# Routed down projection of a mixture-of-experts kernel: hidden rows as stationary operand instead of the weights

**Profile.** One profiled execution on the slowest core, in us unless ns is written; L12 is line 12 of the kernel. 1 busy time (PEld: TensorE's weight loads), 2 busy tenths in 40 slices (PEclk: granted clock), 3 DMA queues, 4 the chain that ended last, 5 costly groups with the idle time before them and its releaser, 6 DMA issues.

```text
span 619.1 us, 17774 instructions
## 1 busy us (share of the span) xinstructions
PE 486.8 (79%) x4413; PEld 365.8 (59%) x4414; DVE 462.7 (75%) x1649; ACT 447.3 (72%) x960; POOL 322.8 (52%) x336
## 2 busy tenths in 40 slices
PE   1476666677665663599879999999999999997993
PEld 0354444555454542267657777777777777784773
DVE  6378888888878875496557777777777777774896
ACT  2375566665556664568579899999999999997881
POOL 4023677777776777683005555555555555555000
PEclk9779677777777775699999999999999999999998
DMA  6511222222222511102113232323222322221998
GB/s 174 162 27 37 76 62 65 68 64 68 69 83 82 149 45 47 36 31 69 35 36 86 69 85 68 85 68 85 68 83 71 84 70 81 73 64 50 273 296 235
DMA packets 76013, 53.92 MB, mean 87 GB/s; under 512 B 15554, under 2 KB 69067, under 8 KB 75988
## 3 DMA queue, kind: packets, MB, share of 16 engines
q1 hardware_dynamic: 67012, 34.57, 21.8%
q0 software_dynamic: 8976, 19.04, 8.8%
HBM read 29.30 MB, written 24.28 MB: 87 GB/s over the span
## 4 chain that ended last, share of the span: by engine, by line
PE 43%; POOL 21%; issue 14%; DVE 9%; DMA 6%; ACT 4%; SPq 2%; DVEq 0%; POOLq 0%; ACTq 0%
POOL expert_rows L457 16%; PE bank L1239 6%; PE bank L1217 5%; PE bank L1241 5%; PE bank L1240 5%; PE bank L1219 5%; PE bank L1218 5%; PE bank L1228 5%; POOL rstd L469 4%; PE bank L1207 3%; DMA w_f<-w 3%; DMA w_f<-expert_results 2%; DVE is_rel L938 1%; DVE acc L1039 1%; POOL var_eps L467 1%
## 5 line engine op out<-in xcount | busy, mean ns | idle before, releaser
L497 POOL DMA_INDIRECT expert_results<-xn,yid x144 | 142.0, 986 | 142.0 <-DVE xn L1026 119.1
L457 POOL DMA_INDIRECT expert_rows<-rowbuf,pos x128 | 134.9, 1054 | 59.7 <-issue 36.2
L619 ACT ACTIVATE axT<-bank,bias_t 128x256 f32<-128x256 f32 x288 | 119.4, 465 | 18.8 <-PE bank L1219 12.8
L1076 PE MATMUL bank<-axT,xnT 128*64 128x128 f32 (+1 forms) x768 | 61.8, 318 | 25.4 <-ACT axT L533 25.4
L1217 PE MATMUL bank<-xth,w_h 128*128 128x256 f16 x288 | 78.6, 273 | 1.2 <-DVE xtl L1015 0.9
L1219 PE MATMUL bank<-xth,w_l 128*128 128x256 f16 x288 | 78.5, 273 | 0.0
L1218 PE MATMUL bank<-xtl,w_h 128*128 128x256 f16 x288 | 78.5, 273 | 0.0
L519 ACT ACTIVATE rowbuf<-acc,shift,rstd 128x256 f32 (+1 forms) x64 | 33.2, 590 | 56.9 <-DVE shift L798 37.3
L1001 DVE SCALAR_TENSOR_TENSOR is_rel<-axT,is_rel 128x512 f16<-128x512 f32 x72 | 50.0, 694 | 32.2 <-ACT is_rel L627 32.2
L1076 PEld LDWEIGHTS bank<-axT,xnT 128*64 128x64 f32 x768 | 49.3, 172 | 39.0 <-issue 19.5
L1001 DVE SCALAR_TENSOR_TENSOR hid_parts<-axT,hid_parts 128x512 f16<-128x512 f32 x72 | 49.9, 692 | 27.1 <-ACT hid_parts L627 27.1
(11 more groups left out here) (180 smaller groups left out, 1385.7 us busy)
## 6 DMA issues: line engine op xcount, KB each, us to landing
xt<-expert_rows SPq DMA_DIRECT2D x72, 130.0 KB, 2.3
w_f<-expert_results SPq DMA_DIRECT2D x16, 512.0 KB, 5.5
acc<-x SPq DMA_DIRECT2D x16, 256.0 KB, 3.0
out<-acc SPq DMA_DIRECT2D x8, 512.0 KB, 3.9
w_f<-w SPq DMA_DIRECT2D x1, 2304.0 KB, 16.4
expert_results<-xn,yid POOLq DMA_INDIRECT x144
adj_sb<-adj SPq DMA_DIRECT2D x16, 128.0 KB, 2.3
expert_rows<-rowbuf,pos POOLq DMA_INDIRECT x128, 2.3
```

Source lines behind the costliest of these rows:

```text
L457: nc.gpsimd.indirect_dma_start(out=rows_dram[:, :], out_offset=bass.IndirectOffsetOnAxis(ap=pos[:, c, t, j:j + 1], axis=0), in_=rowbuf[:, ...
L497: nc.gpsimd.indirect_dma_start(out=results_dram[:, :], out_offset=bass.IndirectOffsetOnAxis(ap=yid[:, c, h:h + 1], axis=0), in_=yt[:, c, h ...
L619: last = nc.scalar.activation(hid[:, f, RB * c:RB * (c + 1)], bank[:, 2 * c + f // 2, RB * (f % 2):RB * (f % 2 + 1)], ACT.Gelu, bias=bias_ ...
L1076: MM(out_ps, xnT[:, c, n * NODES:(n + 1) * NODES], axT[:, rels[0]:rels[-1] + 1, n * NODES:(n + 1) * NODES], start=(n < 2), stop=False, ski ...
```

**Starting point.**

| | before |
|---|---|
| time, median of 3 | 621.66 us |
| profiled execution's own span | 619.1 us |
| busy over the span: PE, DVE, ACT, POOL | 79%, 75%, 72%, 52% |
| chain that ended last: PE, POOL, issue, DVE | 43%, 21%, 14%, 9% |
| same, lines L1217 to L1219; L1239 to L1241; L1228; L1207 | 5% each; 5 to 6% each; 5%; 3% |
| routed stage, 350 to 450 us, busy: PE, DVE, ACT, POOL | 97.95, 75.88, 92.39, 56.93 us |
| same, granted TensorE clock | 1.00 |
| row transposes L1207, two per tile, first and last start | 311.0 and 553.0 us |
| bias preparation L731 on VectorE (128x128) | 163 ns, at 15.3 us |

**Computes.**

```python
x = x + gnn(layernorm(x), adj)                      # x: 8192 tokens x 128
z = layernorm(x)
shared = gelu(z @ W1s + b1s) @ W2s + b2s            # 128 -> 512 -> 128
rw = softmax(z @ Wr); topw, topi = top_k(rw, 2); topw /= sum(topw)
mask = sum(one_hot(topi, 8) * topw[..., None])
h = gelu(einsum('bsd,edf->bsef', z, W1p) + b1p)
priv = einsum('bsef,efd->bsed', h, W2p) + b2p
x = x + shared + einsum('bsed,bse->bsd', priv, mask)
```

**Patch.** Each 128-row block of gelu outputs is now the stationary operand and the weights of W2 move, 128 columns at a time, as in the shared down projection; the result has tokens on partitions. The bias of the expert is added by a matmul that opens the accumulation (ones against a two-row high and low bias table, padded with zeros to 128 rows). The transposes back, their wait, the ScalarE copy with bias, and the yT buffer go. VectorE scales and gates straight from the first 256 columns of the bank. The bias table is prepared for all nine experts, and GpSimd clears it at the start.

```diff
@@ -99,10 +99,9 @@
         w2_l = sb("w2_l", [P, E + 1, FC, D], F16)
         b1_f = sb("b1_f", [P, (E + 1) * FC], F32)
         b1_rows = sb("b1_rows", [E + 1, F], F32)
-        b2_in = sb("b2_in", [E + 1, D], F32)
-        b2_f = sb("b2_f", [P, D], F32)
+        b2_f = sb("b2_f", [2, (E + 1) * D], F32)
         xn = sb("xn", [P, 2, TPG, D], F32)
-        b2_rows = sb("b2_rows", [P, D], F16)
+        b2_rows = sb("b2_rows", [P, E + 1, D], F16)
         b2_ones = sb("b2_ones", [P, P], F16)
         tri = sb("tri", [P, P], BF16)
         ones = sb("ones", [P, P], BF16)
...
@@ -443,6 +438,7 @@
             nc.gpsimd.memset(padrows[:, :, :], 0.0).then_inc(s_prep, 1)
             nc.gpsimd.memset(diag[:, :, :, :], 0.0).then_inc(s_prep, 1)
             nc.gpsimd.memset(minus_half[:, :, :], -0.5).then_inc(s_prep, 1)
+            nc.gpsimd.memset(b2_rows[:, :, :], 0.0).then_inc(s_prep, 1)
             def fill(k, c, i):
 
                 if i is None or i >= 2:
...
@@ -626,17 +622,9 @@
                         act.wait_ge(s_hid, 2 * t + f // 2 + 1)
                         nc.scalar.activation(parts[c][:, 0, f - 1:f + 1, 0:RB], hid[:, f - 1:f + 1, RB * c:RB * (c + 1)],
                                              ACT.Copy, scale=HS).then_inc(s_high, 1)
-                if has(i, -1, RTILES):
-
-                    o = 1 - c
-                    if i is None or i >= 3:
-                        act.wait_ge(s_back, t - 2)
-                    act.wait_ge(s_down, t)
-                    nc.scalar.activation(yT[:, o, :], bank[:, 4 + o, 0:RB], ACT.Identity, bias=bias_t[:, FC, bass.ds(t - 1, 1)],
-                                         scale=UNSCALE2).then_inc(s_yT, 1)
 
             act.wait_ge(s_sh_down, 2 * HALF)
-            pipeline(act, body, RTILES, 0, 1)
+            pipeline(act, body, RTILES, 0, 0)
 
 
             act.wait_ge(s_low, 2 * RTILES)
...
@@ -727,15 +715,16 @@
             V.scalar_tensor_tensor(wr_l[:, :], wr_f[:, :], WS, wr_h[:, :], ALU.mult, ALU.subtract).then_inc(s_setup, 1)
             def bias_rows():
 
+                flat = b2_rows[0:2, :, :].rearrange("p e d -> p (e d)")
                 V.memset(b2_ones[:, :], HS * WS / BS)
-                V.tensor_scalar(b2_h[:, :], b2_f[:, :], BS, None, ALU.mult).then_inc(s_b2, 1)
+                V.tensor_scalar(b2_h, b2_f[:, :], BS, None, ALU.mult).then_inc(s_b2, 1)
                 dve.wait_ge(s_b2, 1)
-                V.scalar_tensor_tensor(b2_rows[:, :], b2_f[:, :], BS, b2_h[:, :], ALU.mult, ALU.subtract).then_inc(s_b2, 1)
+                dve.wait_ge(s_prep, 4)
+                V.scalar_tensor_tensor(flat, b2_f[:, :], BS, b2_h, ALU.mult, ALU.subtract).then_inc(s_b2, 1)
                 dve.wait_ge(s_b2, 2)
-                V.tensor_scalar(b2_rows[:, :], b2_rows[:, :], cst[:, C_PART + 1:C_PART + 2], None, ALU.mult).then_inc(s_b2, 1)
+                V.tensor_scalar(flat, flat, cst[0:2, C_PART + 1:C_PART + 2], None, ALU.mult).then_inc(s_b2, 1)
                 dve.wait_ge(s_b2, 3)
-                V.scalar_tensor_tensor(b2_rows[:, :], b2_h[:, :], cst[:, C_PART:C_PART + 1], b2_rows[:, :],
-                                       ALU.mult, ALU.add).then_inc(s_b2, 1)
+                V.scalar_tensor_tensor(flat, b2_h, cst[0:2, C_PART:C_PART + 1], flat, ALU.mult, ALU.add).then_inc(s_b2, 1)
 
             def first_norm(k, c, i):
                 g = 2 * k + c
...
@@ -1022,9 +1011,9 @@
                     dve.wait_ge(s_xtail, t - 1)
                     tail = xtail[:, bass.ds(t - 2, 1), :, :].rearrange("p a h w -> p (a h) w")
                     V.tensor_copy(yid[:, c, :], tail[:, :, 0].bitcast(I32))
-                    dve.wait_ge(s_back, t - 1)
-                    V.tensor_tensor(yt[:, c, :, :], bank[:, 4 + c, RB:2 * RB].rearrange("p (h d) -> p h d", d=D),
-                                    tail[:, :, 1:2].to_broadcast([P, RH, D]), ALU.mult).then_inc(s_yt, 1)
+                    dve.wait_ge(s_down, t - 1)
+                    V.scalar_tensor_tensor(yt[:, c, :, :], bank[:, 4 + c, 0:RB].rearrange("p (h d) -> p h d", d=D), UNSCALE2,
+                                           tail[:, :, 1:2].to_broadcast([P, RH, D]), ALU.mult, ALU.mult).then_inc(s_yt, 1)
                 if has(i, 0, RTILES):
                     hidden_low(t, c, 1)
 
...
@@ -1144,7 +1133,7 @@
                 pe.wait_ge(s_sh_low, 2 * (u + 1))
                 if i is None or i >= 2:
                     pe.wait_ge(s_sh_acc, u - 1)
-                MM(bank[:, 4 + c, :], b2_ones[:, :], b2_rows[:, :].unsqueeze(1).to_broadcast([P, TPG, D]),
+                MM(bank[:, 4 + c, :], b2_ones[:, :], b2_rows[:, E:E + 1, :].to_broadcast([P, TPG, D]),
                    start=True, stop=False, skip_group_check=True)
                 for t in range(TPG):
                     for f in range(FC):
...
@@ -1221,24 +1211,21 @@
                             last.then_inc(s_up, 1)
                     if f == 2 and has(i, 0, RTILES) and has(i, 1, RTILES):
                         e_next = expert(pe, t + 1, i)
-                    if f == 2 and has(i, -2, RTILES):
-
-                        pe.wait_ge(s_yT, t - 1)
-                        for h in range(RH):
-                            last = nc.tensor.transpose(bank[:, 4 + c, RB + h * P:RB + (h + 1) * P], yT[:, c, h * P:(h + 1) * P], ident)
-                        last.then_inc(s_back, 1)
                 if has(i, -1, RTILES):
 
                     if i is None or i >= 3:
                         pe.wait_ge(s_yt, t - 2)
+                    MM(bank[:, 4 + o, 0:RB], b2_ones[:, :], b2_rows[:, bass.ds(e_last, 1), :].to_broadcast([P, RH, D]),
+                       start=True, stop=False, skip_group_check=True)
                     hold(pe, s_low, 2 * t)
-                    for f in range(FC):
-                        ps = bank[:, 4 + o, 0:RB]
-                        high, low = (parts[o][:, w, f, 0:RB] for w in range(2))
-                        wh, wl = (w[:, bass.ds(e_last, 1), f, :].rearrange("p a d -> p (a d)") for w in (w2_h, w2_l))
-                        MM(ps, wh, high, start=(f == 0), stop=False)
-                        MM(ps, wh, low, start=False, stop=False)
-                        last = MM(ps, wl, high, start=False, stop=(f == FC - 1))
+                    for h in range(RH):
+                        for f in range(FC):
+                            ps = bank[:, 4 + o, h * D:(h + 1) * D]
+                            high, low = (parts[o][:, w, f, h * P:(h + 1) * P] for w in range(2))
+                            wh, wl = (w[:, bass.ds(e_last, 1), f, :].rearrange("p a d -> p (a d)") for w in (w2_h, w2_l))
+                            MM(ps, high, wh, start=False, stop=False, skip_group_check=True)
+                            MM(ps, high, wl, start=False, stop=False, skip_group_check=True)
+                            last = MM(ps, low, wh, start=False, stop=(f == FC - 1), skip_group_check=True)
                     last.then_inc(s_down, 1)
                 if has(i, 0, RTILES) and has(i, 1, RTILES):
                     pe.reg_mov(expert_of[o], e_next)
...
@@ -1249,7 +1236,7 @@
             expert_of = [pe.alloc_register(f"expert_of_{c}") for c in range(2)]
             for c in range(2):
                 pe.reg_mov(expert_of[c], expert(pe, 0, 0))
-            pipeline(pe, body, RTILES, 1, 2, 3)
+            pipeline(pe, body, RTILES, 1, 1, 3)
 
 
             pe.wait_ge(s_hid, 2 * RTILES)
...
@@ -1301,8 +1288,7 @@
         "w2": np.concatenate([g["W2p"], g["W2s"][None]]),
         "b1": np.concatenate([g["b1p"], g["b1s"][None]]),
         "b1T": chunks(np.concatenate([g["b1p"].reshape(-1), g["b1s"]])),
-        "b2": np.concatenate([g["b2p"], g["b2s"][None]]),
-        "b2s": np.ascontiguousarray(np.broadcast_to(g["b2s"], (P, D))),
+        "b2": np.ascontiguousarray(np.broadcast_to(np.concatenate([g["b2p"].reshape(-1), g["b2s"]]), (2, (E + 1) * D))),
         "constants": constants,
         "places": places,
     }
```

More of the change, by code:

```diff
@@ L71, with build @@
 K_ALL = K_SPARE + E * RH
-def build(nc, x, adj, a_relT, t_relT, time_w, wr, w1, w2, b1, b1T, b2, b2s, constants, places, out, rows_dram, results_dram):
+def build(nc, x, adj, a_relT, t_relT, time_w, wr, w1, w2, b1, b1T, b2, constants, places, out, rows_dram, results_dram):
     x_v = x.rearrange("(t p) d -> p t d", p=P)
@@ L174, in build @@
         hid_parts = sb("hid_parts", [P, 2, FC, GROUP], F16)
-        b2_h = hid_parts[:, :, :, :].rearrange("p w f n -> p (w f n)")[:, 0:D]
+        b2_h = hid_parts[:, :, :, :].rearrange("p w f n -> p (w f n)")[0:2, 0:(E + 1) * D]
         hid_parts2 = is_rel[:, :, :, :].rearrange("p c r n -> p (c r n)")[:, 0:FC * GROUP].bitcast(F16).rearrange(
@@ L179, in build @@
         xt = sb("xt", [P, 2, RH, RW], F32)
-        bias_t = sb("bias_t", [P, FC + 1, RTILES], F32)
+        bias_t = sb("bias_t", [P, FC, RTILES], F32)
         xth = sb("xth", [P, 2, RB], F16)
         xtl = sb("xtl", [P, 2, RB], F16)
-        yT = sb("yT", [P, 2, RB], F32)
         yt = xn[:, :, 0:RH, :]
```

(18 more changed lines are left out.)

**Outcome.** Change in run time: +2.1%.

The kernel after takes 634.17 us (median of 4, 633.43 to 634.52) against 621.17 us before in the same comparison: ratio 1.0209, interval 1.0197 to 1.0221. It is 13 us slower.

A forecast was written before the change was run, and what follows sets the result against it. TensorE was taken to bound the routed stage: 0.43 less 0.11 is 0.32 us per tile, 23 us over 72. With 4 us taken back, about 1 us tail gain and perhaps 1 us preparation cost: 603 us, range 593 to 614.

The forecast's parts named there:

- TensorE sets the pace, busy 97.95 of 100 us.: Routed stage: TensorE bounds the tiles, 3.41 us apart, and the chain of waits runs over it alone; ScalarE busy 92.4.
- The gain from the two output transposes, 0.43 us per tile.: Routed tiles on TensorE: removing two fp32 output transposes saves their busy time, 31 us or 0.43 us per tile.
- 24 matmuls of 128 columns cost what 12 of 256 cost.: Routed down projection: both shapes take 1.31 us per tile with weight loads hidden, so no gain and no loss.
- The bias matmul, 0.11 us.: Routed tiles on TensorE: one added bias matmul of 256 columns costs 0.11 us per tile.
- The strongest way to the other side.: Routed down projection: register-addressed matmuls starting every 0.075 us would add 0.5 us per tile, giving about 639 us; slower 0.05.
- a fixed stall of the table read: Routed tiles: the stall for reading the expert number, partly before the removed transposes, should stay; 4 us taken back.
- The side terms.: Outside TensorE's tile sum: ScalarE loses a 0.46 us copy, shorter tail gains about 1 us, early preparation shows perhaps 1 us.
- ScalarE's removed copy: Routed tiles: the 0.46 us bias copy goes, leaving about 2.85 us of ScalarE work per tile, just below TensorE.
- The preparation of 1152 bias columns on two partitions: Early in the kernel: costs VectorE some 4 us, of which perhaps 1 us shows.

**Why the prediction was wrong.**

**The main cause.** In the routed stage the limit was not TensorE's array but the processor that works through TensorE's instruction queue: address arithmetic for the weights of the chosen expert, the read of the expert number, semaphore increments. One extra semaphore increment per tile in the kernel before, which nobody waits for and which gives the array no work, made it 10.9 us slower (620.91 to 631.76 us); the same increment, in the kernel after with the register addresses of the down projection replaced by a fixed expert, cost nothing (608.80 and 607.74 us). The change took work off the array and off ScalarE and put more into that queue, so it lost: the tile went from 3.41 to 3.57 us, 11.5 us over the stage. In the kernel after this rests on its trace and on two runs that took queue operations out: 608.80 us with a fixed expert, 622.93 us without the bias matmul.

**"TensorE sets the pace, busy 97.95 of 100 us."** This step failed. TensorE's own work in a tile of before is 1.31 + 1.31 us of matmuls, 0.22 us for the row transposes and 0.27 us for the output transposes, 3.11 of 3.41 us. The shortest intervals between the queue's operations add up to 3.36 us of the 3.45 us that a tile takes in the middle of the stage, and in that stretch its wait for VectorE's low part never holds it up. The busy share hid this: a matmul of 256 columns is recorded with 0.27 us but can be followed after 0.11 us, so rows overlap and small gaps do not show as idle time. The chain of waits named TensorE, and gave "issue" only for what no instruction on the array covered.

**The gain from the two output transposes, 0.43 us per tile.** This step failed with the first. The 0.43 us are recorded busy time, of which the next matmul overlaps a part: from the first of them to that matmul it is 0.27 us, and that is what the removal freed on the array. The wait in front of them was the queue processor reading the expert number, which stayed in the kernel. In the queue they had only the calculation of one value to wait for, in every other tile, 0.07 us per tile on average. With the transposes gone and no bias matmul either, the kernel took 622.9 us, no better than the kernel before on the same chip (621.7 us). No run removed the transposes alone.

**"24 matmuls of 128 columns cost what 12 of 256 cost."** True for the array: with a fixed expert they start 0.055 us apart, weight loads hidden. With register addresses the first four groups of three take 0.24 us each, as long as the queue processor needs for one group, instead of 0.165 us. But that is a place where the shortage shows and not its cause: with the loops swapped, so that each address serves six matmuls in a row, those groups took 0.73 instead of 0.96 us together and the wait before the last chunk of the up projection grew instead; only 4.5 us came back.

**The bias matmul, 0.11 us.** The size was about right (without it 11 us less, 0.12 us per tile of 3.57), but by luck, for a reason that was not seen. In the queue it brings its address and itself: the way from the last up group to the operation that computes the value to wait for takes 0.112 + 0.092 + 0.124 = 0.33 us, against 0.11 or 0.20 us, in turn, before. That is 0.17 us per tile, the bulk of what was lost. The 12 additional matmuls add only 0.04 us to the queue (0.15 instead of 0.11 us to the next operation), since the last twelve need no register. Less the 0.07 us for the transposes, this makes 0.14 of the 0.16 us by which the tile grew.

**The strongest way to the other side.** The prediction's rival was register addresses beside short matmuls, with 639 us at a chance of 0.05. It named the right resource, and 634 us came close to its time, but in part by luck: it expected the loss at the short matmuls alone, 0.5 us per tile, where they lost 0.30 us, and swapping the loops showed that even this comes back elsewhere. In the kernel before, with its 256-column matmuls, a fixed expert in the down projection also gave 12.7 us (621.7 to 609.0 us). The evidence was there in the trace of before, in the rows on the output transposes:

```profile
L1228 PE MATMUL bank<-cst,yT x144: 272/273/332, 319.9 to 563.5; 128*128 128x128 f32 x144
its engine sat idle before it (us, times) until:
  ACT yT L635: 18.1, 45
  issue: 13.4, 39
```

The 13.4 us of "issue" are the largest of any TensorE line of the stage; the prediction took them for a fixed stall of the table read. The 18.1 us that the profile puts down to ScalarE's copy are of the same kind: the copy had ended 0.15 to 0.87 us before, and the transposes started right behind the table read.

**The side terms.** ScalarE's removed copy had no visible effect; in the kernel before nothing waited for it once the table read was done. Only with a fixed expert in the kernel before did the output transposes wait for it. The preparation of 1152 bias columns on two partitions takes 3.9 us of VectorE at 15 us (four operations of 0.68, 1.35, 0.51 and 1.41 us), and the first routed tile starts no later than before (310.3 against 311.0 us), so nothing of it shows.

**What stays open.** With a fixed expert the kernels before and after meet at 609.0 and 608.8 us, 3.21 and 3.19 us per tile, though TensorE's own work is 3.11 and 2.95 us. So even then the change would have gained nothing. The traces name different waits behind the same time: before, the output transposes start 0.05 us after ScalarE's copy in 58 of 59 tiles; after, the down projection waits for VectorE's low part in 59 of 60, and VectorE in turn for ScalarE's high part in many. No run shortened either, so that they are the next limit is read from the traces and not shown. The 2.7 us by which the part behind the last row transpose grew was not traced to a cause: the same part took 65.8 to 69.2 us over the experiments.

**What to carry to other kernels.**

When an engine looks 98% busy with instructions addressed by registers, add up the shortest intervals between the operations of its queue over one loop pass before calling the array the limit. Usual intervals will not do: they come near the period also where the queue waits (3.12 of 3.22 us with the fixed expert, where the shortest give 2.59). If the sum of the shortest is close to the period, as with 3.36 of 3.45 us here, a change pays by the queue operations it removes, and matmuls or transposes taken away are worth little. A cheap test is an instruction that only the queue sees, such as a semaphore increment nobody waits for: if the time rises by its interval, the queue is full. The durations of these queue operations understated them two- to threefold (51 ns recorded, 151 taken), so use distances between starts. And before believing a wait that the profile puts down to an engine, look when that engine had ended.

**What the runs showed of the hardware.**

- A register operation for an address in TensorE's queue is recorded with 32 to 46 ns and takes about 0.09 to 0.1 us to the next operation (0.11 to 0.12 us with a matmul or two between), a semaphore increment 51 ns and 0.15 us, the read of one table entry with its check, from its start to the next group, 0.67 us in the kernel after.
- Matmuls and weight loads with constant addresses cost the queue processor little: with the fixed expert, 24 matmuls and 24 loads lay between a semaphore increment and the next register operation, and this distance was usually 0.46 us, of which 0.15 us are the increment's. In the tile at 439 us the array had started only seven of the 24 by then; the queue runs ahead by that much.
- A lead of 17 matmuls is worth, by estimate, 0.9 us at 0.055 us each and 1.9 us at 0.109. In the kernel before, at 0.109 us, it did not hide an additional increment, as the queue had no slack in which to build the lead up again; that this is the reason is argued, not tested.
